# Attention of the second layer: AV in 64-row tiles with the row of ones beside V, and fillers in bunches

## The diff under test

AV takes the same shape as QK: tiles of 64 rows (keys) and 128 columns. In the buffer of V a block of 64 ones now stands between the two heads of a pair, so that one matmul gives output and sums of a head together; the upper and the lower 64 keys are two matmuls that add into the same bank. Four steps of AV are done together: first the four "straight" pairs (upper keys with head 0, lower keys with head 1), and after the next QK the four "crossed" pairs. Fillers become single 128x128 matmuls, done in a bunch after the first QK of every four steps. The sums come out on the other half of the partitions than the outputs, so GpSimd's queue moves them with two transfers per block; the reciprocal is taken later, and the steps of VectorE on outputs are split in halves. One buffer more holds exponentials (7), one less each holds inputs and finished outputs (5 and 9). The core of the diff:

```diff
-LAG = 2
-NP = 6
+NP = 7
 NU = 16
 NS = NU * 64
 NXH = 4
+NAT = 9
...
+    K.slots = [[] for m in range(256)]
+    K.pro = [("V", 0, t) for t in range(16)] + [(c, 0, k) for k in range(4) for c in "KQ"]
+    K.tail = [("W", 1, t) for t in range(16, 24)] + [("D", 63, 0)]
+    K.tail += [("W", 1, t) for t in range(24, 32)]
     for u in range(NU):
+        p = u % 4
+        turns = [("U", u, 0), ("U", u, 1)]
+        values, outs, kq = [], [], []
+        if p >= 2 and u < 14:
+            values = [("V", (u + 2) // 4, 8 * (p - 2) + t) for t in range(8)]
         if u < 15:
+            kq = [(c, u + 1, k) for k in range(4) for c in "KQ"]
         if u in (8, 9):
+            outs = [("W", 0, 16 * (u - 8) + t) for t in range(16)]
+        if p == 3 or u == 9:
+            order = turns + values + outs + kq
+        else:
+            order = turns + kq + values + outs
+        pieces = [(g, j) for g in order for j in range(8)]
+        size = len(pieces) if u < 15 else 128
+        for k in range(16):
+            K.slots[16 * u + k] += pieces[size * k // 16:size * (k + 1) // 16]
+    for k in range(8):
+        K.slots[248 + k] += [(("W", 1, 2 * k + t), j) for t in (0, 1) for j in range(8)]
+    for m in range(63):
+        K.slots[4 * m + 6].insert(0, (("D", m, 0), 7))
+    done = [g for g in K.pro]
+    for slot in K.slots:
+        done += [g for g, j in slot if j == 7]
+    done += K.tail
+    K.F = {g: f for f, g in enumerate(done)}
...
-        if LAG <= i < NS + LAG:
-            p3_pe_av(K, i - LAG)
-        for g, j in p3_pieces(K, i):
-            p3_pe_piece(K, g, j)
...
+        c, r = divmod(i, 4)
+        if r == 0:
+            for g, j in K.slots[c]:
+                p3_pe_piece(K, g, j)
+        elif c >= 1 and r < 3:
+            p3_pe_av(K, 4 * c - 4, r)
...
-def p3_pe_av(K, i):
-    pe, S, t = K.pe, K.S, K.nc.tensor
-    u, kt = i // 64, i % 16
-    if kt == 0:
-        pe.wait_ge(S.v_od, i // 16)
-        pe.wait_ge(S.v_fe, K.F[("V", u // 4, 15)] + 1)
-    pe.wait_ge(S.a_ex, i + 1)
-    pr = K.Pr[i % NP]
-    for par in (0, 1):
-        t.matmul(bank(K, 4)[par * 64:par * 64 + 64, :], p3_vk(K, u, kt, par),
-                 pr[:, par * 512:(par + 1) * 512],
-                 start=kt == 0, stop=kt == 15, skip_group_check=True)
-    for par in (0, 1):
-        mm = t.matmul(bank(K, 5)[par * 64:par * 64 + 64, :], K.onesb[:],
-                      pr[:, par * 512:(par + 1) * 512],
-                      start=kt == 0, stop=kt == 15, skip_group_check=True)
-    mm.then_inc(S.p_av, 1)
+    p3_pe_av(K, NS - 4, 2)
+    for g in K.tail[1:]:
+        for j in range(8) if g[0] != "D" else (7,):
+            p3_pe_piece(K, g, j)
+
+
+def p3_pe_av(K, a, r):
+
+    pe, S = K.pe, K.S
+    if r == 1:
+        if a % 16 == 0:
+            pe.wait_ge(S.v_od, a // 16)
+            pe.wait_ge(S.v_fe, K.F[("V", a // 256, 15)] + 1)
+        pe.wait_ge(S.a_ex, a + 4)
+        pe.wait_ge(S.p_av, a)
+        for k in range(4):
+            mm = p3_pe_near(K, a + k)
+        mm.then_inc(S.p_tl, 1)
+    else:
+        pe.wait_ge(S.p_tl, a // 4 + 1)
+        for k in range(4):
+            p3_pe_cross(K, a + k).then_inc(S.p_av, 1)
+
+
+def p3_pe_near(K, i):
+    t, pr = K.nc.tensor, K.Pr[i % NP]
+    c = (i // 64 % 6 * 16 + i % 16) * 192
+    t.matmul(bank(K, 4), K.vk[0:64, c:c + 128], pr[0:64, 0:512],
+             start=i % 16 == 0, stop=False, skip_group_check=True)
+    return t.matmul(bank(K, 5), K.vk[64:P, c + 64:c + 192], pr[64:P, 512:D],
+                    start=i % 16 == 0, stop=False, skip_group_check=True)
+
+
+def p3_pe_cross(K, i):
+    t, pr = K.nc.tensor, K.Pr[i % NP]
+    c = (i // 64 % 6 * 16 + i % 16) * 192
+    t.matmul(bank(K, 5), K.vk[0:64, c + 64:c + 192], pr[0:64, 512:D],
+             start=False, stop=i % 16 == 15, skip_group_check=True)
+    return t.matmul(bank(K, 4), K.vk[64:P, c:c + 128], pr[64:P, 0:512],
+                    start=False, stop=i % 16 == 15, skip_group_check=True)
...
-    for par in (0, 1):
-        hs = slice(par * 64, par * 64 + 64)
-        if kind in "KQ":
-            xb = p3_xk(K, u // 8, 4 * n)
-            pe.wait_ge((S.wk_ld if kind == "K" else S.wq_ld)[u % 2], 16 * (u // 2 + 1))
-            w = (K.wk if kind == "K" else K.wq)[u % 2]
-            mm = t.matmul(o[hs].rearrange("p (a b) -> p a b", a=4),
-                          w[:, j * P + par * 64:j * P + par * 64 + 64], xb[:, :, j, :],
-                          start=j == 0, stop=j == 7, skip_group_check=True)
...
+    if kind in "KQ":
+        xb = p3_xk(K, u // 8, 4 * n)
+        pe.wait_ge((S.wk_ld if kind == "K" else S.wq_ld)[u % 2], 16 * (u // 2 + 1))
+        w = (K.wk if kind == "K" else K.wq)[u % 2]
+        mm = t.matmul(o.rearrange("p (a b) -> p a b", a=4), w[:, j * P:(j + 1) * P],
...
+    v.memset(K.vk.ap().rearrange("p (k g e) -> p k g e", g=3, e=64)[:, :, 1, :], 1.0)
...
+        if i % 16 == 2 and i >= 18:
+            p3_ve_end(K, i // 16 - 1)
+        if i % 16 == 10 and i >= 18:
+            p3_ve_recip(K, i // 16 - 1)
+        if i % 16 == 13 and i >= 18:
+            p3_ve_norm(K, i // 16 - 1)
...
-    v.tensor_tensor(K.prod[:], K.OD[:, 0:512], K.uT[u % 2][:, qc * 512:(qc + 1) * 512],
+    cols = slice(qc * 512, (qc + 1) * 512)
+    v.tensor_tensor(K.prod[0:64, :], K.OD[0:64, 0:512], K.uT[u % 2][0:64, cols], ALU.mult)
+    v.tensor_tensor(K.prod[64:P, :], K.OD[64:P, 512:D], K.uT[u % 2][64:P, cols],
                     ALU.mult).then_inc(S.v_pr, 1)
+
+
+def p3_ve_recip(K, m):
+
+    K.ve.wait_ge(K.S.d_sh, 32 * (m + 1))
+    K.nc.vector.reciprocal(K.Rc[:], K.Rc[:])
...
-        v.reciprocal(K.Rc[:], K.OD[:, 512:D])
         v.drain()
-        v.tensor_tensor(K.tq[:], K.tq[:], K.OD[:, 0:512], ALU.add)
-        v.drain()
-        c = (u // 4 % 10) * 2048 + (u % 4) * 512
-        v.tensor_tensor(K.at[:, c:c + 512], K.tq[:], K.Rc[:], ALU.mult).then_inc(S.v_at, 1)
+        v.tensor_tensor(K.OD[0:64, 0:512], K.tq[0:64, :], K.OD[0:64, 0:512], ALU.add)
+        v.tensor_tensor(K.OD[64:P, 512:D], K.tq[64:P, :], K.OD[64:P, 512:D], ALU.add)
+
+
+def p3_ve_norm(K, m):
+
+    v = K.nc.vector
+    v.drain()
+    c = (m // 4 % NAT) * 2048 + (m % 4) * 512
+    v.tensor_tensor(K.at[0:64, c:c + 512], K.OD[0:64, 0:512], K.Rc[0:64, :], ALU.mult)
+    v.tensor_tensor(K.at[64:P, c:c + 512], K.OD[64:P, 512:D], K.Rc[64:P, :],
+                    ALU.mult).then_inc(K.S.v_at, 1)
...
+def p3_gp(K):
+    gp, S, g = K.gp, K.S, K.nc.gpsimd
+    for m in range(64):
+        gp.wait_ge(S.v_od, m + 1)
+        gp.wait_ge(S.v_at, m)
+        g.dma_start(K.Rc[0:64, :], K.OD[64:P, 0:512]).then_inc(S.d_sh, 16)
+        g.dma_start(K.Rc[64:P, :], K.OD[0:64, 512:D]).then_inc(S.d_sh, 16)
 
```

More of the change, by code:

```diff
@@ L1089 @@
 NXH = 4
+NAT = 9
 def p3_plan(K):
-    K.wins = []
-    for m in range(64):
-        K.wins.append([])
+    K.slots = [[] for m in range(256)]
+    K.pro = [("V", 0, t) for t in range(16)] + [(c, 0, k) for k in range(4) for c in "KQ"]
+    K.tail = [("W", 1, t) for t in range(16, 24)] + [("D", 63, 0)]
+    K.tail += [("W", 1, t) for t in range(24, 32)]
     for u in range(NU):
[L1098 to L1102, removed]
+        p = u % 4
[3 more added lines that the diff above has]
+            values = [("V", (u + 2) // 4, 8 * (p - 2) + t) for t in range(8)]
@@ L1103, in p3_plan @@
         if u < 15:
-            g += [(c, u + 1, k) for k in range(4) for c in "KQ"]
+            kq = [(c, u + 1, k) for k in range(4) for c in "KQ"]
         if u in (8, 9):
[L1106 to L1140, removed]
+            outs = [("W", 0, 16 * (u - 8) + t) for t in range(16)]
@@ L1150, in sem @@
             return K.stack.enter_context(nc.semaphore(name))
-        K.xk = [sb(f"xk{i}_", [P, 4 * D], BF16) for i in range(6)]
+        K.xk = [sb(f"xk{i}_", [P, 4 * D], BF16) for i in range(5)]
         K.wk = [sb(f"wk{i}_", [P, D], BF16) for i in (0, 1)]
@@ L1157, in phase3 @@
         K.qT = [sb(f"qT{i}_", [P, 2048], BF16) for i in (0, 1)]
-        K.vk = sb("vk", [P, 6 * 2048], BF16)
+        K.vk = sb("vk", [P, 6 * 16 * 192], BF16)
         K.uT = [sb(f"uT{i}_", [P, 2048], BF16) for i in (0, 1)]
-        K.at = sb("at", [P, 10 * 2048], BF16)
+        K.at = sb("at", [P, NAT * 2048], BF16)
         K.Pr = [sb(f"Pr{i}_", [P, D], BF16) for i in range(NP)]
@@ L1166, in phase3 @@
         K.Rc = sb("Rc", [P, 512], F32)
-        K.vsq = sb("vsq", [P, 512], F32)
         K.ssq = sb("ssq", [P, 128], F32)
@@ L1179, in phase3 @@
         S.nx_ld, S.p_nx, S.v_nx = sem("nx_ld"), sem("nx_spread"), sem("nx_ready")
-        S.xk_ld = [sem(f"xk_ld{i}") for i in range(6)]
+        S.xk_ld = [sem(f"xk_ld{i}") for i in range(5)]
+        S.d_sh, S.p_tl = sem("d_moved"), sem("tiles_swapped")
         S.p_f, S.v_fe = sem("fill_done"), sem("fill_taken")
@@ L1192, in phase3, with p3_vk4 @@
         p3_sp(K)
-def p3_vk(K, u, kt, par):
-    c = (u % 6) * 2048 + kt * P + par * 64
-    return K.vk[:, c:c + 64]
+        p3_gp(K)
+def p3_vk4(K):
```

(120 more changed lines are left out.)

## The program it belongs to

```python
def _L1_attn_ref(x, Wq, Wk, Wv, Wo, xsa_scale):
    ...
    q, k, v = (proj(Wq), proj(Wk), proj(Wv))       # 16 heads of 64
    scores = jnp.einsum('bhqd,bhkd->bhqk', q, k) * SCALE
    attn = jax.nn.softmax(scores, axis=-1)
    out = jnp.einsum('bhqk,bhkd->bhqd', attn, v)
    dot = jnp.sum(out * v, axis=-1, keepdims=True)
    v_norm_sq = jnp.sum(v * v, axis=-1, keepdims=True) + EPS
    out = out - xsa_scale * (dot / v_norm_sq) * v
    out = out.transpose(0, 2, 1, 3).reshape(B, S, D_MODEL)
    return jnp.einsum('bsd,ed->bse', out, Wo)
```

## The kernel as it stood

| | |
|---|---|
| times of the kernel, us | 4420.44 and 4954.63 (median 4687.54) |
| the profiled execution's own time, us | 4420.42 |
| its span on the slowest core, us | 4419.4 |
| spans of the 8 cores, us | 4395.1 to 4419.4 |
| granted TensorE clock, mean of a core | 0.968 to 0.976 |
| exponentials of this attention (first to last start), us | 2007.3 to 3355.0 |
| busy in the whole span: TensorE, VectorE, ScalarE | 92%, 54%, 45% |
| chain that ended last: TensorE, VectorE | 83%, 5% |

### Its profile

One profiled execution on the slowest core, in us unless ns is written; L12 is line 12 of the kernel. 1 busy time (PEld: TensorE's weight loads), 2 busy tenths in 40 slices (PEclk: granted clock), 3 DMA queues, 4 the chain that ended last, 5 costly groups with the idle time before them and its releaser, 6 DMA issues.

```text
span 4419.4 us, 74232 instructions; the slowest of 8 cores (4395.1 to 4419.4 us)
## 1 busy us (share of the span) xinstructions
PE 4050.2 (92%) x28222; PEld 2022.8 (46%) x28222; DVE 2389.3 (54%) x3336; ACT 2001.8 (45%) x2547; POOL 227.7 (5%) x425
## 2 busy tenths in 40 slices
PE   2888888699999999969999999999997799999999
PEld 2777677444444444433333333333333344444444
DVE  2556788412222555464555554465553566676665
ACT  2766444234433122207778776677882122222222
POOL 0111111111000111000000000000000000000000
PEclk9999789799999999979999999999999799999999
DMA  8444445576444444350000012200004411111111
GB/s 156 145 147 145 143 141 150 126 206 166 125 131 139 146 155 142 114 182 11 6 15 11 6 34 71 91 13 6 6 1 130 124 48 44 41 48 48 44 41 39
DMA packets 156788, 390.92 MB, mean 88 GB/s; under 512 B 20629, under 2 KB 37141, under 8 KB 155927
## 3 DMA queue, kind: packets, MB, share of 16 engines
q1 hardware_dynamic: 107208, 216.26, 15.3%
q0 software_dynamic: 49232, 169.90, 14.2%
HBM read 304.31 MB, written 109.05 MB: 94 GB/s over the span
## 4 chain that ended last, share of the span: by engine, by line
PE 83%; DVE 5%; DMA 4%; DVEq 3%; issue 2%; another core or an unknown queue 2%; ACT 1%; SPq 0%; ACTq 0%
PE ps L1550 10%; PE ps L901 10%; PE ps L1580 10%; PE ps L859 9%; PE ps L454 8%; PE ps L1241 8%; PE ps L1219 7%; PE ps L1245 5%; PE ps L1274 5%; PE ps L894 3%; DMA s_x<-xh_ 2%; PE ps L1281 2%; DVE OD L1374 2%; DVEq L699 1%
## 5 line engine op out<-in xcount | busy, mean ns | idle before, releaser
L1314 ACT ACTIVATE Pr_<-ps 128x1024 bf16<-128x1024 f32 x1024 | 1030.8, 1026 | 333.6 <-PE ps L1219 318.8
L859 PE MATMUL ps<-xnB,w1f 128*128 128x512 bf16 x2048 | 460.4, 383 | 23.0 <-DMA w1f<-s_w1t 14.4
L1596 ACT ACTIVATE h<-z 128x512 bf16<-128x512 f32 x256 | 161.2, 630 | 703.3 <-DVE z L1619 703.3
L1550 PE MATMUL ps<-u,q 128*128 128x512 fp8e4 x2048 | 467.6, 382 | 10.3 <-DVE z L1619 5.4
L1241 PE MATMUL ps<-Pr_,vk 128*64 128x512 bf16 x2048 | 416.1, 402 | 49.2 <-DVE OD L1374 49.0
L901 PE MATMUL ps<-w2f,hT 128*128 128x512 fp8e4 x2048 | 447.2, 379 | 0.0
L1580 PE MATMUL ps<-u,q 128*128 128x512 fp8e4 x2048 | 447.2, 379 | 0.0
L937 ACT ACTIVATE hT<-ps,b1c 128x512 bf16<-128x512 f32 x256 | 175.2, 687 | 562.2 <-PE ps L859 558.3
L1219 PE MATMUL ps<-qT_,kT_ 64*128 64x512 bf16 x2048 | 399.1, 386 | 2.0 <-ACT Pr_ L1314 1.0
L1245 PE MATMUL ps<-Pr_,onesb 128*64 128x512 bf16 x2048 | 393.1, 379 | 0.0
L859 PEld LDWEIGHTS ps<-xnB,w1f 128*128 128x128 fp8e4 x2048 | 198.8, 99 | 259.4 <-issue 37.5
(11 more groups left out here) (172 smaller groups left out, 5345.4 us busy)
## 6 DMA issues: line engine op xcount, KB each, us to landing
wna<-L_ffn_W POOLq DMA_DIRECT2D x128, 512.0 KB, 4.3
wnb<-L_ffn_W POOLq DMA_DIRECT2D x128, 512.0 KB, 6.6
xt<-x_in SPq DMA_DIRECT2D x16, 1024.0 KB, 8.5
xr<-x_in SPq DMA_DIRECT2D x32, 512.0 KB, 3.7
s_x<-xr SPq DMA_DIRECT2D x32, 512.0 KB, 3.9
xh_<-s_x SPq DMA_DIRECT2D x64, 256.0 KB, 3.1
s_x<-xh_ SPq DMA_DIRECT2D x64, 256.0 KB, 3.3
x<-s_x SPq DMA_DIRECT2D x32, 512.0 KB, 3.3
```

Source lines behind the costliest of these rows:

```text
L859: mm = t.matmul(o, K.w1f[:, ft * D + j * P:ft * D + (j + 1) * P], xb[:, :, j, :], start=j == 0, stop=j == 7)
L1314: a.activation(K.Pr[i % NP][:], bank(K, 2 * (i % 2), 2), AF.Exp, bias=-14.0, scale=0.125).then_inc(S.a_ex, 1)
L1550: mm = t.matmul(bank(K, n % 2).rearrange("p (a b) -> p a b", a=4), K.q1[it % 3][:, j * P:(j + 1) * P], w1[:, 4 * fc:4 * fc + 4, j, :], sta ...
```

## Expected

TensorE set the pace before; afterwards ScalarE bounds filler-poor stages and TensorE richer ones, some 1210 us. Adding 15 us for late fillers gives 1225 against 1350 us, 125 us gained: 4295 us, range 4230 to 4410 us.

## On the chip

Slower: a run takes 2.0% more time than it did.

The changed kernel takes 4508.17 us (median) against 4420.67 us for the kernel before, timed beside it: a ratio of 1.0196, interval 1.0183 to 1.0209. It is slower by 2.0% (the interval reaches to either side of 2%), where I forecast 4295 us. The profiled execution has a span of 4504.6 us on its slowest core (4480.8 to 4504.6 us over the cores). Some executions of both kernels had a die at a lower clock; all ratios here leave them out.

What follows compares the result with a forecast made beforehand.

Steps and rivals of the forecast that it cites:

- fillers that VectorE takes late: Second layer's attention: 15 us added for late emptying; three more half-height VectorE passes per block, 133 us, mostly off the path.
- the price of changing shape: Second layer's attention: going from column tiles to row tiles and back costs 0.10 and 0.12 us per step, 225 us over 1024.
- the rival: QK and AV: any pair of row tiles costs 0.32 us, giving about 4455 us; no separate chance, slower by over 2% 0.13.
- The 49.0 us that AV had waited for the copy of the sums: AV's waiting for the copy of the sums before the change: most of it goes, with AV running steps later.
- the new waits in a bunch of four: Stages with more fillers, bound by TensorE at 4.7 us and more: about 0.2 us new wait for an exponential per bunch.
- the others bound by ScalarE: Seven head pairs with 10 filler groups: exponentials set the pace, 4 x 1.03 = 4.1 us per four steps.
- the 169 us that were to be saved on changes of shape: Second layer's attention: only the filler bunch, once in four steps, still changes shape, 56 us instead of 225 us.

## Afterwards

### Why the prediction was wrong

**The main cause.** The changed kernel is 88 us slower because the product D, one short matmul per block that needs a filler bank too, stands inside a filler group of eight matmuls in 59 of 63 blocks. Fillers use two banks in turn, and a D inside a group takes the turn that the group needs: the group must wait until VectorE has emptied the one just ended, while VectorE is still copying the block's outputs and forming the product. That made 97 us of waits of up to 2.8 us in the bunch before a D and 20 us right after one; behind one of them, of 2.33 us, TensorE ran at a granted clock of 0.50 (1.2 GHz), and over the whole stretch of the exponentials (the stage) at 0.96. With D moved to the next boundary between groups and nothing else touched, the kernel took 4376.0 us beside 4408.9 us for the kernel before, a ratio of 0.9925 (0.9907 to 0.9943) instead of 1.0196: 2.7%, 119 us, hang on that place alone. TensorE's waits for VectorE fell from 147.7 to 78.9 us and the stage's clock rose from 0.96 to 0.99. Beside the 4420.67 us of the first timing that ratio makes 4388 us, so of the 213 us by which 4295 us was missed some 120 us are the misplaced D; of the 93 us left some 50 us are the waits for VectorE that stay (78.9 us, in which some 13 us are D itself, against the 15 us of the forecast).

**The step that failed.** The forecast set 15 us for "fillers that VectorE takes late", with VectorE's added work "mostly off the path". That term measured 147.7 us of waits. The amount of VectorE's work was the wrong measure for it. With the reciprocal left out, 214 us of VectorE's work, the kernel took 4474.6 us, 21 us less than the changed kernel on that chip; with half of the elementwise product that D is made from left out, 44 us of work that stands right before the emptying of the bank, it took 4430.0 us, 65 us less. What counts is what stands in VectorE's order between the end of a group and its emptying, and whether the next group has a bank of its own meanwhile. The order of turns could be read from the plan in the diff: D is put at the head of a bunch, and bunches of 5, 9 and 13 matmuls do not end with groups of 8.

**What was left out: the clock.** The forecast's sum took every matmul at 0.22 us, and a lower clock stood nowhere in it. From the changed kernel to the one with D between groups TensorE's busy time in the stage falls from 1257.2 to 1198.2 us with the same matmuls. 63 records are missing in the second (14 us at 0.22 us each), so 45 us are clock. The Trainium skill, page "TensorE: Matmul & The Clock Gate", section "HAM oscillation — how this bites in real kernels", describes such a chain for waits on DMA, after which the next matmuls run at the lower clock. The trace agrees, with VectorE in the place of the DMA: after a wait of 2.33 us six matmuls took 2.72 us at a clock of 0.50.

**What was right: the price of changing shape.** The forecast read 0.10 and 0.12 us out of the steps of before as the price of going from one tile shape to another. In the changed kernel QK (the scores, in 64-row tiles) takes 0.22 us behind another row tile and 0.32 us behind fillers, and the straight pairs of AV, the first half of the product with V, 0.21 us each; the rival, that row tiles always take 0.32 us, is out. The Trainium skill, page "TensorEngine Tiling (Array Packing)", section "Key Properties", says that changing the tiling mode drains TensorE. The trace shows no drain as such, but the 0.10 us that QK takes longer behind fillers (0.32 against 0.22 us) agrees with it. The 49.0 us that AV had waited for the copy of the sums also went; 1.4 us of waiting for an exponential are left.

**A second term too small: the new waits in a bunch of four.** The forecast had 0.2 us of waiting for an exponential in each of 136 bunches with many fillers, 27 us, and the others bound by ScalarE at 4.1 us for four exponentials. A bunch with 5 fillers takes 4.30 us (2057.09 to 2061.39 us), and one with 9 takes 5.16 us (2291.08 to 2296.24 us with D between groups). Their passes are 17 and 21 at 0.215 us, 3.66 and 4.52 us, so 0.64 us stand beside them in either: about 0.23 us for the two changes of shape, 0.10 us for the first crossed pair and 0.3 us around the wait for an exponential. That makes 0.4 us beyond the changes of shape; if each of 256 bunches is like these two, some 100 us instead of 27 us. The forecast had part of that in another place, since it put the bunches with few fillers at ScalarE's 4.1 us: all of its sum but the 15 us was 1210 us, against 1225 us below, so this cost it only some 15 us. In the bunch with 9 fillers TensorE's sequence sets the pace; in the one with 5 ScalarE is nearly full as well (four exponentials in 4.17 us of 4.30 us).

**The sum, with what was measured.** This is an estimate from the rows above. The steps have 3 x 1024 passes and the fillers 1791 (960 of K and Q, 384 of V, 384 of W, 63 of D), at 0.215 us 1046 us; the short transposes add about 15 us (256 at 0.06 us, an estimate) and the bunches 256 x 0.64 = 164 us: 1225 us. With the 147.7 us of waits, some 45 us for the clock and 14.7 us of waits for exponentials that are longer than usual this gives 1432 us for the changed kernel, measured 1449.5 us; with 78.9 us and 17.6 us, and a clock of 0.99, it gives 1321 us for D between groups (1308 us without the 13 us of D that the 78.9 us hold a second time), measured 1327.0 us. So what the change gains without the misplaced D is about 20 us in the stage, since 0.4 us per bunch and 79 us of waits eat most of what the tiles save. Some 58 of those 79 us stand right behind a D, which still takes a turn of the banks when it is between groups; a D with a bank of its own was not tried, and neither was each part of this sum by itself.

### What to carry to other kernels

When groups of work share a few banks in turn, the order of their ends is the order of the turns: a single short product put inside a group takes a whole turn and turns double buffering into waiting, so place such pieces between groups and check it in the plan. Judge an engine that empties banks by what stands in its queue ahead of the emptying, not by its share of busy time. And before work is put into bunches, go through one bunch instruction by instruction, waits included: 0.4 us in each of 256 bunches make some 100 us, against the 169 us that were to be saved on changes of shape.

### What the runs showed of the hardware that was not expected

Work taken from one engine gave back more than its own time on another: 44 us less of VectorE's work ahead of a wait saved 65 us. The waits got shorter (1.4 to 1.7 us at the most instead of 2.2 to 2.5 us, for K and Q; 32 us in all), and the granted clock of the stage rose from 0.96 to 0.99, which is worth some 30 us of TensorE's busy time. And the first pair of the second half of AV (the crossed pairs) behind a QK takes 0.31 us though its tile shape is the same as that of the QK ahead of it (0.22 us); whether that is the change of banks between the two halves of rows or the wait for the first half (the straight pairs) to finish was not tried.
